# A vision-transformer block on eight cores: x loads on ScalarE's queue, two weights fetched in wide runs, and a new order of steps

## The diff under test

Three things are changed. The x loads are issued by ScalarE in place of SyncE. The LoRA weights `Bm` and the projection `Wproj` are fetched in wide runs into buffers that are free at that time (the first attention's `p0` and the result's `y`), and ScalarE copies them into the layout that the transposes want (`spaced_b`, `spaced_p`); the transposes of `Bm` become a step of their own, `turn_b`. `PLAN` and `SLOTS` are new for all steps.

```diff
-        "load0", "load1", "load2", "keep_high1", ...          # SyncE's steps
+        "keep_high1", ...
-        "pooled_rows", "high1", ...                           # ScalarE's steps
+        "load0", "load1", "load2", "pooled_rows", "high1", ...
...
-    "load0": (60, 640, 1421, 2130, 3369, 4199, 5515, 6096),
+    "load0": (45, 844, 1551, 4323, 6214, 7403, 7894, 11176),
-    "load1": (108, 864, 1560, 2683, 3464, 4722, 5563, 7231),
+    "load1": (374, 1832, 2965, 3554, 6700, 8261, 9554, 10092),
-    "load2": (250, 1096, 2177, 2933, 4152, 4817, 5655, 7062),
+    "load2": (0, 2192, 3758, 5180, 5704, 8867, 10544, 11968),
...
-    "mx1_0": (4604, 5996, 7608, 9990, 10471, 14027, 17663, 19325),
+    "mx1_0": (5220, 7304, 9796, 11467, 14696, 16237, 18455, 22169),
...
-    "load_wa": (1184,),
-    "weights_a": (2350,),
-    "weights_b": (1607,),
-    "weights_c": (2989,),
-    "weights_d": (4247,),
+    "load_wa": (124,),
+    "weights_a": (1657,),
+    "weights_b": (1234,),
+    "weights_c": (0,),
+    "weights_d": (1115,),
...
-            "weights_c": [(nat_b[:, m, :].rearrange("p (e r) -> p e r", e=E), bm_src[m]) for m in range(6)],
-            "weights_d": [(nat_p[:, m, t, :, 0:DH], pr_src[m, :, t]) for m in range(2) for t in range(3)]
+            "weights_c": [(nat_b.rearrange("p e k r -> p e (k r)"), Bm.rearrange("e (p k) r -> p e (k r)", k=BK))],
+            "weights_d": [(nat_w, Wproj.rearrange("(m p) d -> p m d", p=GR))]
...
-                elif step[:4] == "load":                      # SyncE
-                    t = int(step[4])
-                    last = XT * i + t - X_TILES
-                    if last >= 0:
-                        sp.wait_ge(dve_done, at(last // XT, f"pooling{last % XT}"))
-                    sp.dma_start(x_buffer(i, t)[:], x_tile(i, t)).then_inc(x_landed(i, t)[0], 16)
...
+                if step in LOADS:                             # ScalarE
+                    t = int(step[4])
+                    last = XT * i + t - X_TILES
+                    if last >= 0:
+                        act.wait_ge(dve_done, at(last // XT, f"pooling{last % XT}"))
+                    act.dma_start(x_buffer(i, t)[:], x_tile(i, t)).then_inc(x_landed(i, t)[0], 16)
...
+                elif step == "turn_b":                        # TensorE
+                    claim(i, "turn_b")
+                    pe.wait_ge(act_done, at(0, "spaced_b"))
+                    for k in range(BK):
+                        ins = pe.transpose(place("turn_b", i)[:, 128 * k:128 * k + BP], by_k[:, k, :], ident[0:BP, 0:BP])
+                    ins.then_inc(pe_done, 1)
...
+                elif step == "spaced_b":                      # ScalarE
+                    wait_weights(act, "weights_c")
+                    copy(by_k.rearrange("p k (e r) -> p k e r", e=E), nat_b.rearrange("p e k r -> p k e r"))
+                elif step == "spaced_p":
+                    wait_weights(act, "weights_d")
+                    act.wait_ge(act_done, at(i, "weight_pads"))
+                    copy(nat_p[:, :, :, :, 0:DH].rearrange("p m t j d -> p (m t j) d"),
+                         nat_w.rearrange("p m (n d) -> p (m n) d", d=DH))
```

More of the change, by code:

```diff
@@ L31 @@
     "sp": (
-        "load0", "load1", "load2", "keep_high1", "stack_high1", "keep_middle1", "stack_middle1", "keep_low1",
+        "keep_high1", "stack_high1", "keep_middle1", "stack_middle1", "keep_low1",
         "stack_low1", "keep_high2", "stack_high2", "keep_middle2", "stack_middle2", "keep_low2", "stack_low2",
@@ L53 @@
         "max_ones2", "weight_pads", "pads", "gram_rows", "folded", "turned_q", "turned_k", "turned_v",
-        "turned_p", "turned_r",
+        "spaced_b", "turned_b", "spaced_p", "turned_p", "turned_r",
     ),
@@ L59 @@
         "mx2_2", "mx2_3", "mx2_4", "mx2_5", "mt2", "st2_0", "st2_1", "st2_2", "st2_3", "st2_4", "st2_5", "av2",
-        "out2", "cen_turn", "cen_gram", "fold", "turn_q", "turn_k", "turn_v", "turn_p", "turn_r",
+        "out2", "cen_turn", "cen_gram", "fold", "turn_q", "turn_k", "turn_v", "turn_b", "turn_p",
+        "turn_r",
     ),
@@ L67 @@
 PLAN = {
[12 rows of a table removed]
[L80 to L87, removed]
@@ L88 @@
-    "spread": (2628, 3100, 4962, 6502, 8067, 10429, 13343, 14521),
-    "scaled": (2720, 3192, 5090, 6721, 8184, 10486, 13400, 14611),
[45 rows of a table removed]
[L135 to L156, removed]
@@ L157 @@
-    "hwt": (9230, 11829, 12944, 15907, 18815, 21302, 23809, 25515),
-    "hwt_rows": (9323, 11988, 13182, 16000, 18908, 21395, 23902, 25626),
-    "weight_rows": (9297, 11962, 13012, 16026, 18882, 21369, 23876, 25600),
[51 rows of a table removed]
-    "result": (15464, 17966, 21592, 23467, 25342, 27313, 28848, 29992),
[L212 to L218, removed]
@@ L219 @@
-    "load_wa": (1184,),
-    "weights_a": (2350,),
-    "weights_b": (1607,),
-    "weights_c": (2989,),
-    "weights_d": (4247,),
-    "centre": (1056,),
-    "cen_turn": (1158,),
-    "cen_turned": (1330,),
-    "cen_gram": (1636,),
-    "gram_rows": (1680,),
-    "fold": (1790,),
-    "folded": (2200,),
-    "turn_q": (4322,),
-    "turned_q": (4966,),
-    "turn_k": (3844,),
-    "turned_k": (4060,),
-    "turn_v": (3649,),
-    "turned_v": (3866,),
-    "turn_p": (5601,),
-    "turned_p": (5932,),
@@ L239 @@
-    "turn_r": (2444,),
-    "turned_r": (2570,),
[12 rows of a table added]
+    "pooled": (2256, 4387, 6364, 7482, 8919, 11737, 13584, 15158),
+    "pooled_rows": (2392, 4523, 6515, 7619, 9089, 11874, 13721, 15302),
+    "gram": (2434, 4565, 6557, 7872, 9157, 12044, 14001, 15351),
+    "prod": (2503, 4633, 6693, 7941, 9246, 12212, 14070, 15423),
+    "var": (2547, 4677, 6781, 8020, 9290, 12265, 14127, 15480),
+    "variance": (2594, 4724, 6888, 8125, 9398, 12311, 14372, 15603),
+    "deviation1": (2619, 4749, 6913, 8150, 9508, 12395, 14420, 15628),
@@ new lines @@
+    "deviation_cols": (2860, 4831, 6995, 8397, 9591, 12513, 14787, 15841),
+    "spread": (2944, 4857, 7021, 8423, 10724, 12607, 15032, 17977),
+    "scaled": (3006, 4919, 7083, 8583, 10786, 12735, 15111, 18128),
[45 rows of a table added]
+    "hidden": (7939, 11125, 13356, 15968, 18950, 21845, 24676, 27393),
+    "stats": (8061, 11183, 13494, 16321, 19050, 21903, 24762, 27498),
+    "moments": (8254, 11254, 13963, 16483, 19212, 22065, 24924, 27582),
+    "token_var": (8379, 11288, 13997, 16634, 19337, 22260, 24971, 27836),
@@ new lines @@
+    "deviation2": (8404, 11313, 14022, 16659, 19362, 22285, 24996, 27860),
+    "normal": (8514, 12059, 14107, 16812, 19539, 22802, 25155, 27942),
+    "xt": (8590, 12172, 14183, 17870, 20879, 23721, 26455, 28359),
+    "xt_high": (8705, 12440, 14337, 18192, 21008, 24084, 26693, 28513),
+    "xt_low": (8744, 12317, 14298, 17985, 21048, 23877, 26654, 28474),
+    "route": (8821, 12509, 14790, 18305, 21094, 24217, 26916, 28651),
+    "rmax": (8942, 12637, 15227, 18426, 21214, 24337, 27037, 28772),
@@ new lines @@
+    "rsub": (8968, 12772, 15325, 18452, 21240, 24363, 27063, 28798),
+    "rexp": (9065, 12803, 15421, 18483, 21338, 24459, 27196, 28824),
+    "rsum": (9096, 12870, 15460, 18700, 21370, 24490, 27226, 28915),
+    "rinv": (9122, 12896, 15486, 18726, 21396, 24516, 27252, 28953),
+    "rprob": (9148, 12922, 15621, 18752, 21422, 24542, 27279, 28991),
+    "rtop": (9174, 12948, 15659, 18778, 21448, 24568, 27304, 29017),
+    "ridx": (9207, 12981, 15704, 18811, 21630, 24601, 27338, 29050),
+    "ridxf": (9283, 13099, 15822, 18857, 21676, 24647, 27383, 29096),
@@ new lines @@
+    "rpick": (9309, 13229, 15860, 18883, 21702, 24673, 27410, 29122),
+    "rcomb": (9416, 13325, 15956, 18979, 21798, 24951, 27562, 29218),
+    "weighted": (9547, 13352, 15983, 19006, 21824, 24989, 27694, 29245),
+    "hwt": (9890, 13452, 16090, 19274, 22342, 25040, 27814, 29334),
+    "hwt_rows": (10044, 13568, 16205, 19449, 22458, 25194, 27968, 29494),
+    "weight_rows": (10005, 13608, 16245, 19410, 22498, 25155, 27930, 29455),
[51 rows of a table added]
+    "result": (18278, 21474, 24160, 26828, 28674, 31242, 32621, 33961),
@@ new lines @@
+    "store": (18369, 21538, 24225, 26893, 29082, 31308, 32686, 34026),
+    "max_ones1": (419,),
+    "max_ones2": (1108,),
+    "masks": (0,),
+    "weight_pads": (889,),
+    "pads": (90,),
+    "load_cen": (43,),
+    "load_wa": (124,),
[3 more added lines that the diff above has]
+    "weights_d": (1115,),
+    "centre": (825,),
+    "cen_turn": (919,),
+    "cen_turned": (1116,),
+    "cen_gram": (1148,),
+    "gram_rows": (1533,),
+    "fold": (1301,),
+    "folded": (1596,),
@@ L241 @@
+    "turn_q": (2735,),
+    "turned_q": (2838,),
+    "turn_k": (2664,),
+    "turned_k": (2758,),
+    "turn_v": (2873,),
+    "turned_v": (3010,),
+    "turn_b": (1789,),
+    "turned_b": (1912,),
+    "spaced_b": (1672,),
+    "spaced_p": (1782,),
+    "turn_p": (1889,),
+    "turned_p": (2016,),
+    "turn_r": (2806,),
+    "turned_r": (2918,),
 }
@@ L247 @@
 SLOTS = {
-    "pooled": (10, 10, 11, 10, 10, 11, 7, 7),
```

(70 more changed lines are left out.)

## The computation

```python
pooled = x.reshape(Bb, Cc, n, K, n, K).sum(axis=(3, 5))
h = einsum('bcij,ce->bije', pooled, channel_weights)      # tokens
h = concatenate([cls_tok, h], axis=1)
h = h + attn(layernorm(h))                                # causal, w_attn, w_proj
...
probs = softmax(xf @ Wg.T + bg); top_w, top_idx = top_k(probs, 2)
combine = zeros((t, 8)).at[arange(t)[:, None], top_idx].add(top_w)
hx = einsum('td,erd->ter', xf, A) + ba                    # rank 16
delta = (einsum('ter,eor->to', hx * combine[:, :, None], Bm) + combine @ bb) * 2.0
qkv = xf @ Wqkv.T + bqkv + delta
out = attention(qkv) @ Wproj.T + bproj
```

## Baseline

| what | before |
|---|---|
| median of 3 runs | 376.78 us (376.1 to 379.0) |
| profiled execution, slowest core (span) | 379.2 us; the cores lie at 362.1 to 379.2 us |
| TensorE matmul busy | 303.9 us (80%) |
| TensorE weight load busy (beside the matmuls) | 239.6 us (63%) |
| VectorE busy | 227.0 us (60%) |
| ScalarE busy | 188.8 us (50%) |
| GpSimd busy | 87.8 us (23%) |
| DMA | 44.37 MB in 35321 packets, 11456 of them under 512 B |

### Its profile

How to read it: one execution, slowest core, us unless ns; L and a number is a source line. 1 busy time by engine, 2 the same in 40 slices (tenths; PEclk the granted TensorE clock), 3 DMA queues, 4 the chain that set the end, 5 groups by cost and what they waited for, 6 DMA issues and landing times.

```text
span 379.2 us, 7451 instructions; the slowest of 8 cores (362.1 to 379.2 us)
## 1 busy us (share of the span) xinstructions
PE 303.9 (80%) x2734; PEld 239.6 (63%) x2734; DVE 227.0 (60%) x500; ACT 188.8 (50%) x299; POOL 87.8 (23%) x104
## 2 busy tenths in 40 slices
PE   0137726398679899999999999999998899797864
PEld 0002515255557767878887888879787788576643
DVE  3552421372286774386985987768686767656822
ACT  6401203615124334627578486595866564557650
POOL 5116752543576511013020211000100102010000
PEclk9999999999995855999999999999999999999996
DMA  7999979969999621665735891870621701716000
GB/s 186 242 225 235 232 93 218 209 136 178 210 226 210 159 43 38 81 113 97 97 78 87 162 158 37 138 105 0 119 28 38 118 25 48 116 51 110 3 16 16
DMA packets 35321, 44.37 MB, mean 117 GB/s; under 512 B 11456, under 2 KB 32406, under 8 KB 35286
## 3 DMA queue, kind: packets, MB, share of 16 engines
q1 hardware_dynamic: 35286, 43.91, 59.4%
HBM read 35.42 MB, written 8.47 MB: 116 GB/s over the span
## 4 chain that ended last, share of the span: by engine, by line
PE 46%; DMA 16%; ACT 12%; SPq 10%; DVE 6%; issue 5%; POOL 3%; DVEq 0%; POOLq 0%
DMA xs<-in_x_dram 11%; SPq L592 8%; PE banks L1076 6%; PE banks L851 6%; PE banks L1159 6%; DMA kept<-pieces 4%; ACT stack L1171 4%; PE banks L962 3%; PE banks L824 3%; PE banks L1036 3%; PE banks L871 3%; PE banks L1074 3%; PE banks L874 2%; PE banks L1089 2%; POOL xs L730 2%
## 5 line engine op out<-in xcount | busy, mean ns | idle before, releaser
L824 PE MATMUL banks<-stack 104*128 104x197 bf16 (+2 forms) x384 | 49.6, 249 | 8.2 <-ACT stack L1171 4.5
L851 PE MATMUL banks<-stack 96*69 96x197 bf16 (+2 forms) x384 | 50.2, 256 | 2.2 <-DMA stack<-kept 0.6
L1374 DVE TENSOR_REDUCE part<-xs 112x14 f32<-112x896 f32 (+1 forms) x24 | 31.4, 1315 | 32.7 <-POOL xs L730 10.9
L824 PEld LDWEIGHTS banks<-stack 104*128 104x128 bf16 (+1 forms) x384 | 35.3, 112 | 14.6 <-ACT stack L1171 7.0
L851 PEld LDWEIGHTS banks<-stack 96*69 96x69 bf16 (+1 forms) x384 | 36.9, 113 | 11.4 <-issue 3.5
L1171 ACT ACTIVATE stack<-banks 8x788 bf16<-8x788 f32 x48 | 39.4, 821 | 7.9 <-PE banks L862 6.9
L740 POOL TENSOR_TENSOR pieces<-rest,pieces 128x591 bf16<-128x591 f32 x8 | 10.5, 1317 | 89.7 <-ACT pieces L1171 89.7
L827 PE MATMUL banks<-causal_t,ident_b 128*128 128x128 bf16 (+1 forms) x192 | 26.8, 228 | 0.0
L1171 ACT ACTIVATE pieces<-banks 128x591 bf16<-128x591 f32 x16 | 10.7, 667 | 32.0 <-PE banks L1089 15.4
L871 PE MATMUL banks<-p,va 128*32 128x197 f32 x384 | 24.8, 340 | 0.4 <-ACT p L1321 0.2
L1076 PE MATMUL banks<-wp,o_t 128*128 128x192 f32 x96 | 24.1, 396 | 0.0
(11 more groups left out here) (199 smaller groups left out, 721.6 us busy)
## 6 DMA issues: line engine op xcount, KB each, us to landing
xs<-in_x_dram SPq DMA_DIRECT2D x24, 784.0 KB, 13.0
stack<-kept SPq DMA_DIRECT2D x128, 73.9 KB, 4.7
kept<-pieces SPq DMA_DIRECT2D x48, 147.8 KB, 2.8
stack<-kept SPq DMA_DIRECT2D x32, 147.8 KB, 4.6
out_dram<-y SPq DMA_DIRECT2D x8, 96.0 KB
p<-in_L_ffn_Wqkv_dram SPq DMA_DIRECT2D x1, 432.0 KB
out_dram<-y SPq DMA_DIRECT2D x8, 51.8 KB
p<-in_L_attn_w_attn_dram SPq DMA_DIRECT2D x1, 288.0 KB
```

What stands on the lines that cost most here:

```text
L824: ins = pe.matmul(dst, key(i, n, h, KR)[:, k0:k1], query(i, n, h, KR)[:, queries:T], start=True, stop=(n == 1))
L851: ins = pe.matmul(bank[:, k, 0:nk], query(i, n, h, GR)[:, q0:q1], key(i, n, h, GR)[:, 0:nk], start=not first, stop=(not masked or (first a ...
L1374: return dve.tensor_reduce(part[i % 2][:, t, :], x_buffer(i, t)[:, 0:rows * IMG].rearrange("p (r j w) -> p j r w", r=rows, w=P), AX.XY, AL ...
```

## Measured

Slower: a run takes 6.4% more time than it did.

The changed kernel takes 400.19 us (median of 4 runs, 398.62 to 402.81) against 377.89 us before on the same chip. The ratio is 1.064, with a 95% interval of 1.054 to 1.074; measured again on a second chip it is 1.045 (1.027 to 1.064). The change makes the kernel slower by 4 to 6%.

The account below looks back on a forecast made before the run. It took transfers and SyncE's issue queue, not TensorE, to bound the first 140 us. Removing 27.1 us of issue and adding 9 us for later x took 18 us off 376.8: 359 us, with 8 chances in 10 between 345 and 376.

Parts of the forecast that it names:

- TensorE is not the bound in the first 140 us, so an earlier start moves the end almost one for one: First 140 us: TensorE busy 87.5 us; behind them 216 us of work in 239 us, so earlier starts shorten the run.
- 27.1 us of SyncE's issue leave the queue, and 18 us come off: SyncE's early queue: wide weight fetches remove most of 27.1 us of issue; less 9 us for later x, 18 us saved.
- x comes later by some 9 us because of the weights fetched ahead of it: Early x loads: about 2 MB of weights ahead of x at 230 GB/s delay it some 9 us, an estimate.
- The prediction's strongest rival: ScalarE held by x loads on a full queue when it should empty PSUM: 385 us; slower by over 1% given 0.14.

## Afterwards

### Why the prediction was wrong

The main cause of the measured outcome is the new order of the steps, which costs its time mostly through slower matmuls on TensorE. With the old order put back under the otherwise changed kernel it took 380.1 us, where the kernel before took 380.7 us on that chip (ratio 1.008); with the new order it takes 400 us, 4 to 6% above the kernel before.

- **What was never priced.** The prediction costed the transfers and the queues and took the re-ordering of every step as neutral. This is the step that failed: no term of the sum stood for the order, and the order was worth most of the 4 to 6%, against 0.8% for all the rest of the change.
- **The prediction: TensorE is not the bound in the first 140 us, so an earlier start moves the end almost one for one.** The start did come earlier: TensorE's wait for the first stacked pieces fell from 9.9 to 3.4 us on the same core, 4. The end came later, because the speed of TensorE was taken as given. In the new order TensorE reaches many steps before the small results that they need (token deviations, patch sums, row maxima, normalised tokens), and stands idle again and again: on core 4 of the changed kernel, between 40 and 220 us, it waits 7.2 us for the token deviations, 7.1 us for the patch sums, 4.4 us for row maxima and 4.2 us for the normalised tokens. Behind such waits the granted clock falls to 0.5, the lower level of 1.2 GHz (0.50 from 160 to 179 us on the slowest core), and matmuls take longer until it rises again.
- **How much of it is the clock.** The changed kernel executes the same 2736 matmuls on each core under either order. As a mean of the eight cores TensorE is busy 296.1 us with the old order and 315.8 us with the new one (310.0 us on a second chip), and that is 19.7 of the 22.1 us (13.9 of 18.2) by which the spans differ; the rest is idle time. Busy time also grows where matmuls overlap less, so not all of the 19.7 us need be the clock. But in one execution of the changed kernel one core took 378.6 us and another 396.6 us with about the same idle time (81.2 and 77.7 us), and the same 96 matmuls took 360 ns each on the first and 422 ns on the second. And when 90 useless matmuls filled the waits, the kernel took 390.5 us, a ratio of 1.020 in place of 1.045 to 1.064, and the work that counts took 289 us of TensorE. So the low clock is the larger part of what the order costs. Why the waits sit where they do was not settled: moving the pooling of x and its loads earlier made the kernel slower (414.7 us), since ScalarE then stood 46.1 us in waits of its own.
- **The prediction: 27.1 us of SyncE's issue leave the queue, and 18 us come off.** The issue did shrink, to 0.42 and 0.34 us for the two weights. It was not worth 18 us: under the old order the kernel became no faster (ratio 1.008). Little stood behind that issue: on core 4 the first write of the attention pieces started at 46.50 us in place of 48.38. And the DMA engines were full with and without it (share 0.94 over the first 80 us). With the x loads on a queue of their own the small stack transfers landed in 14.9 us, not 9.9, and TensorE's first wait for them grew from 9.9 to 17.8 us on the same core.
- **The prediction: x comes later by some 9 us because of the weights fetched ahead of it.** The sum took 2 MB for the weights; the weight transfers of the trace add up to 1.6 MB. VectorE's first pooling starts at 12.8 us in place of 7.6 us on core 4, and 5.2 us is about half of the 9. It is hardly the weights: with the old order, where x was issued ahead of these two weights, it still started at 11.3 us, because ScalarE issues its first x load at 4.5 us where SyncE did at 0.81 us.
- **The prediction's strongest rival: an x load that finds its queue full now holds ScalarE, 385 us.** Part of it happened (three x issues take 4.18 us at 44 us), but it is not the main cause: with the x loads back on SyncE and the new order kept, the kernel took 395.8 us, a ratio of 1.038. Between nothing and 2.5% may be due to it.

The Trainium skill, "TensorE: Matmul & The Clock Gate", section "HAM oscillation — how this bites in real kernels", says that a kernel whose bursts of matmuls are parted by waits for data keeps falling back to half the clock. The traces agree: from 140 to 220 us the granted clock, as a mean of the eight cores, is 0.80 in the changed kernel (0.85 on the second chip) with the waits as they are, 0.93 and 0.88 in the two runs that filled them with useless matmuls, and 0.97 with the old order.

### What to carry to other kernels

A new order of steps is a change to price by itself: put the old order back under the new code before any other part is blamed. When TensorE is the busiest engine, compare the granted clock and the time of a matmul in each stretch, not the busy share, which was 0.80 of the span in both kernels here; waits of a microsecond that cost little by themselves cost more here through the clock. And taking transfers off a blocked issue queue gained nothing here, where the DMA engines were full: the queue's wait came back as a longer landing time.

### What the runs showed of the hardware that was not expected

The clock also fell behind a short wait. On core 5 of the changed kernel TensorE was busy for 17.69 of the 19 us from 140 to 159 us, at a granted clock of 1.00. Then come these two lines of its timeline (start, duration; idle time and what ended it in brackets) and these windows:

```profile
158.75 0.41 PE L1107 MATMUL banks<-ident,xh 128*128 128x128 f32 x2 [0.89 <-DVE xh L1587]
...
159.73 0.98 PE L1069 MATMUL banks<-var_ones,prod 13*128 13x1 f32 x4 [0.27 <-DVE mxp L1466]
```

```profile
158.00:159.00 1.00, 0.25 (x3) 1.00 0.95 271
159.00:160.00 1.00, 0.73 (x6) 0.59 0.94 268
160.00:179.00 19.00, 18.09 (x94) 0.50 0.45 80
```

One wait of 0.89 us stands just ahead of the fall, a second of 0.27 us comes with it, and about 20 us at half the clock follow, though TensorE is busy for 18.09 of the 19 us from 160 to 179.

The record of the clock can be too good early in a run. On core 0 of the changed kernel it reads 1.00 from 80 to 100 us, and yet the matmuls of the first attention's projection (min/median/max ns, first and last start) are much slower there than in the second half:

```profile
L1087 PE MATMUL banks<-wp,o_t x10: 527/527/689, 96.6 to 100.7; 128*128 128x192 f32 x10
```

```profile
L1087 PE MATMUL banks<-wp,o_t x24: 326/326/430, 264.4 to 295.3; 128*128 128x192 f32 x24
```

527 ns against 326 ns for one shape: the array ran at its lower level though the record says 1.00. It is not one core or one kernel: the matmuls of 112x196 f32 on the patch sums took 528 to 530 ns as a mean in the first 70 us on each of the eight cores, in the kernel before and in the change, at a recorded 1.00, and 330 ns on core 4 of the change between 140 and 220 us. So the early digits of 9 in both clock rows above, and the 1.00 of the earlier trace rows, do not show full speed. The duration of one shape is the surer sign. The Trainium skill, "TensorE: Matmul & The Clock Gate", section "Seeing it yourself", warns that the events of the clock gate in a trace are not to be trusted one by one; this case is another instance.
